# Flux pass of a four-layer graph network: one 512-column product in SBUF in place of eight 64-column products from PSUM

### What does this kernel compute?

```python
def _L2_gnn_ref(x, e, nvec, edge_index, ...):
    def _mlp(x, Wh, bh, Wo, bo, ln_w, ln_b):
        for i in range(Wh.shape[0]):
            x = jax.nn.relu(x @ Wh[i] + bh[i])
        x = x @ Wo + bo
        mu = jnp.mean(x, axis=-1, keepdims=True)
        var = jnp.var(x, axis=-1, keepdims=True)
        return (x - mu) * jax.lax.rsqrt(var + LN_EPS) * ln_w + ln_b
    x_send = x[src]
    x_recv = x[dst]
    ...
    flux_send = jnp.einsum('ecd,ed->ec', fs.reshape(n_e, c, SPACEDIM), nvec)
    flux_recv = jnp.einsum('ecd,ed->ec', fr.reshape(n_e, c, SPACEDIM), nvec)
    a_ws = _mlp((x_send + x_recv) * 0.5, a_Wh, a_bh, a_Wo, a_bo, a_ln_w, a_ln_b)
    flux = 0.5 * (flux_send + flux_recv) - 0.5 * a_ws * (x_send - x_recv)
    agg = jax.ops.segment_sum(flux, dst, num_segments=x.shape[0])
    return x + agg
```

### Which lines change?

Eight instructions on VectorE, each of which takes 64 columns of the network's output in PSUM times the root times 64 columns of fetched rows, become one on 512 columns. It reads the already scaled half of `out` in SBUF and the same fetched rows in SBUF, and so it needs `out` to be written first: a wait on VectorE's own semaphore `t_ready` stands ahead of it.

```diff
                         prior(v, v_ready, g, 1)
-                        for j in range(G):
-                            c = (j % UT) * P + (j // UT) * D
-                            ins = v.scalar_tensor_tensor(out=ub[:, j, :], in0=bank[ybank[g.slot(2)]][:, c:c + D],
-                                                         scalar=rstd[:, j:j + 1], in1=s.rows[g.slot(s.slots)][:, j, CM:CM + D],
-                                                         op0=ALU.mult, op1=ALU.mult)
+                        v.wait_ge(t_ready, done(g))
+                        ins = v.tensor_tensor(ub, out[:, :, D:2 * D], s.rows[g.slot(s.slots)][:, :, CM:CM + D], ALU.mult)
                         ins.then_inc(u_ready, 1)
                         v.wait_ge(u_ready, done(g))
                         v.wait_ge(f_ready, done(g))
```

### Where does the old version spend its time?

One profiled execution on the slowest core, in us unless ns is written; L12 is line 12 of the kernel. 1 busy time (PEld: TensorE's weight loads), 2 busy tenths in 40 slices (PEclk: granted clock), 3 DMA queues, 4 the chain that ended last, 5 costly groups with the idle time before them and its releaser, 6 DMA issues. The chain is left out here.

```text
span 2835.9 us, 50524 instructions
## 1 busy us (share of the span) xinstructions
PE 1909.5 (67%) x12996; PEld 1536.8 (54%) x13092; DVE 1726.2 (61%) x4717; ACT 1476.5 (52%) x6018; POOL 1530.9 (54%) x1612
## 2 busy tenths in 40 slices
PE   3666679983788888788888985555555555555552
PEld 2222259982576767667676775444444444444452
DVE  8999975764465655555655456555555555555534
ACT  2333320011575756665666552666666666666650
POOL 3000000012777777777777732777777777777740
PEclk8999999995898988997988795555555555555555
DMA  2000000013555555555555532222222222222210
GB/s 51 2 0 0 0 1 10 2 37 99 156 149 146 147 145 146 147 146 145 146 146 146 144 77 62 70 70 68 69 69 68 69 69 68 69 70 69 68 35 12
DMA packets 160293, 226.50 MB, mean 80 GB/s; under 512 B 85969, under 2 KB 121787, under 8 KB 160203
## 3 DMA queue, kind: packets, MB, share of 16 engines
q0 software_dynamic: 62720, 180.33, 24.0%
q1 hardware_dynamic: 95715, 44.28, 5.9%
q10 hardware_dynamic: 1768, 0.81, 0.1%
HBM read 215.83 MB, written 9.43 MB: 79 GB/s over the span
## 5 line engine op out<-in xcount | busy, mean ns | idle before, releaser
L2519 POOL DMA_INDIRECT mem<-rows_d,src_i x784 | 743.1, 948 | 256.7 <-issue 237.9
L2519 POOL DMA_INDIRECT mem<-kv_d,src_i x784 | 741.6, 946 | 253.3 <-issue 238.7
L3142 ACT ACTIVATE mem<-mem 128x16 f32<-128x16 f32 x3136 | 632.8, 293 | 3.2
L2771 ACT ACTIVATE mem<-psum,ab 128x512 f32<-128x512 f32 x294 | 201.2, 684 | 383.6 <-PE psum L2717 246.7
L3123 PE MATMUL psum<-ident,mem 8*128 8x8 f32 x784 | 183.2, 358 | 271.6 <-DVE mem L3058 271.6
L3123 PEld LDWEIGHTS psum<-ident,mem 8*128 8x128 f32 x784 | 173.9, 322 | 297.9 <-DVE mem L3058 297.9
L2743 PEld LDWEIGHTS psum<-mem 128*128 128x128 f32 x1568 | 279.5, 211 | 96.3 <-issue 88.1
L3035 DVE TENSOR_TENSOR mem<-psum,mem 128x512 f32<-128x512 f32 x98 | 67.8, 692 | 397.2 <-DMA mem<-kv_d,src_i 397.2
L1142 PE MATMUL psum<-mem 128*125 128x500 bf16 x784 | 209.3, 390 | 145.0 <-DVE mem L1129 122.0
L2717 PE MATMUL psum<-mem,abd 128*128 128x512 f32 x392 | 242.0, 702 | 92.6 <-ACT mem L2771 92.6
L1685 POOL MEMSET mem<- 128x6290 f32 x1 | 5.3, 5340 | 536.5 <-DVE xs L1436 536.5
(11 more groups left out here) (340 smaller groups left out, 3387.6 us busy)
## 6 DMA issues: line engine op xcount, KB each, us to landing
mem<-rel_d SPq DMA_DIRECT2D x392, 64.0 KB
mem<-rows_d,src_i POOLq DMA_INDIRECT x784
mem<-kv_d,src_i POOLq DMA_INDIRECT x784
win<-split_d SPq DMA_DIRECT2D x392, 7.5 KB
mem<-flag_d SPq DMA_DIRECT2D x196, 8.0 KB
split_d<-mem SPq DMA_DIRECT2D x12, 187.5 KB
rows_d<-agg SPq DMA_DIRECT2D x3, 627.0 KB
rows_d<-hid SPq DMA_DIRECT2D x3, 627.0 KB
```

Of the source, the lines that this page charges most:

```text
L2519: pool.indirect_dma_start(self.rows[u][:, j, 0:self.width], None, self.tab, bass.IndirectOffsetOnAxis(ap=src_i[:, c:c + 1], axis=0)).then_ ...
L2771: act.activation(to, z, ACT.Relu, bias=ab[:, i:i + 1]).then_inc(out, 1)
L3142: ins = act.activation(out[:, j, c], r[:, j, D + h * HD:D + (h + 1) * HD], ACT.Copy, scale=out[:, j, D + h:D + h + 1])
```

### How long did it take before?

| what | before |
|---|---|
| time, median of 3 runs | 2837.19 us (2836.71 to 2843.08) |
| profiled execution, its own time | 2838.1 us |
| span of the profile | 2835.9 us |
| TensorE matmul busy | 1909.5 us (67%) |
| VectorE busy | 1726.2 us (61%), 4717 instructions |
| ScalarE busy | 1476.5 us (52%) |
| GpSimd busy | 1530.9 us (54%), 1612 instructions |
| mean granted TensorE clock | 0.741 of full speed |

### What was expected?

The prediction took GpSimd's gathers to bound the flux pass; 2837.2 us less 0.8 for the last group plus 0.5 for lengthened gathers gave about 2837.0 us, range 2833.5 to 2841.5 us.

### Faster or slower?

New time over old: 1.0022, so close to no change.

| | before | after |
|---|---|---|
| median of 22 runs each | 2835.43 us | 2841.33 us |
| ratio to before, 95% interval | | 1.0022 (1.0014 to 1.0029) |
| span of the profile | 2835.9 us | 2843.9 us |
| VectorE busy | 1726.2 us, 4717 instructions | 1641.4 us, 4031 instructions |
| gathers of the flux pass, busy | 743.13 us, mean 948 ns | 748.97 us, mean 955 ns |

A forecast was written before the change was run, and what follows sets the result against it.

The forecast's parts named there:

- GpSimd's gathers bound the flux pass: Flux pass: 784 gathers, one every 1.254 us, so a group arrives every 10.0 us whatever VectorE does.
- VectorE's saving: VectorE, flux pass: busy time falls about 0.93 us a group, 91 us over 98 groups, nearly all becoming waiting for ScalarE.
- the last group: Chain after the last gather, through the last message to the last sums: the change saves about 0.8 us.
- The step that failed: Gathers of the flux pass: the new operation reads both inputs from SBUF and may lengthen a few, +0.5 us.
- The strongest counter-case: Flux pass: one gather a group held up 0.216 us, 21 us in all, time 2858 us; slower by over 0.3% given 0.06.
- The rival that fell: Flux pass: shorter VectorE work shifts the pipeline against row buffers and TensorE's clock; ratio 1.001 to 1.003, no chance given.

### Why was the prediction wrong?

**What was right.** The prediction said that GpSimd's gathers bound the flux pass, one every 1.25 us without pause, and that VectorE's saving would turn into a longer wait for ScalarE. Both hold: VectorE's busy time fell by 84.8 us (91 were forecast), the idle time ahead of the variance rose from 3.3 to 4.0 us a tick, and the gathers did not come faster for it. On the last group the way from the scaling to the addition became 0.74 us shorter (2.26 to 1.52 us, 0.8 forecast). The effect of that on the end can't be read from the profiles, since the time from the last gather of this pass to the first of the attention pass was 88.2 us before, 87.3 after, and 84.4 to 90.7 in the four other kernels that changed this product alone.

**The step that failed.** The prediction counted 0.5 us for gathers that the new operation lengthens, because it reads both inputs from SBUF. This was the right mechanism and the wrong size. The gathers' busy time rose from 743.13 to 748.97 us, 5.8 us where 0.5 was counted, and all of it on the engine that bounds the pass. With 0.7 us off for the last group this gives about 5 us; the medians differ by 5.9 us, ratio 1.0022 (1.0014 to 1.0029), which is 4.0 to 8.2 us. A change of about -0.3 us had been forecast, so the direction was wrong too. That 2841.33 us still lies inside the stated range, 2833.5 to 2841.5 us, is luck: the sum started from 2837.2 us, the median of 3 runs, and over 22 runs the old kernel's median is 2835.43, so the range lay 1.8 us too high.

**What the size could have been read from.** In the old kernel gathers already grew long beside two operations of VectorE. Timeline of the old kernel, each operation and the gather beside it (start us, us):

```profile
963.83 0.35 DVE L2548 TENSOR_SCALAR mem<-mem,third 128x512 bf16<-128x512 bf16 x1
963.93 1.07 POOL L2519 DMA_INDIRECT mem<-rows_d,src_i  x1 [0.30 <-issue]
...
1630.13 0.32 DVE L2553 TENSOR_TENSOR mem<-iota_l,dcol 128x160 f32<-128x160 f32 x1
1630.19 1.08 POOL L2519 DMA_INDIRECT mem<-rows_d,src_i  x1 [0.30 <-issue]
```

The one-hot table of 160 columns (line 2553, 0.32 us, both inputs in SBUF) lengthened 12 gathers, by up to 0.15 us: a gather started at 1630.19 us, 0.05 us after it, and took 1.08 instead of 0.95 us. The comparison on 512 columns of bf16 (line 2548) lengthened 6, by up to 0.13 us, and it has only one tensor as input. All 18 end 0.81 to 0.83 us after the operation's end. A gather of 0.95 us is thus held up if it starts at least 0.13 us before that end, and the earliest held one started 0.04 us after the one-hot table's start. For an operation of 0.69 us this leaves a stretch of 0.52 us. A gather starts every 1.25 us, so an estimated four groups of ten have one in that stretch, which loses 0.26 us on the mean: 0.1 us a group, some 10 us in all. The product did catch 39 gathers in 98 groups, but at 0.17 us on the mean, 6.6 us, because in this trace none started between 0.04 and 0.20 us after it, where the loss is greatest. The two older operations cost 0.9 us in this trace instead of 1.7.

**The main cause, shown.** The new product, which reads both inputs from SBUF, holds up GpSimd's gathers. With one product of the same length that reads PSUM instead of SBUF (and leaves out the root's factor), VectorE was as little busy (1639 us), the gathers took 742.4 us and the time was that of the old kernel, ratio 0.9999 (0.9987 to 1.0012). With three products that read SBUF the gathers took 757.2 us and the ratio was 1.0055 (1.0036 to 1.0074). In the changed kernel's timeline a gather that starts 0.37 us into the product takes 1.14 us instead of 0.95, and every gather that starts 0.2 to 0.55 us into the product ends 0.82 us after it; the next gathers follow at their usual distance. The Trainium skill says so in "SBUF — State Buffer", section "SBUF: two separate sides": VectorE and GpSimd share one pair of ports, and an operation of VectorE with two SBUF inputs takes it for itself against a GpSimd operation that reads SBUF. The trace agrees on that, with gathers of up to 1313 ns. By the same section of the Trainium skill whichever of the two starts first keeps the ports for its whole instruction; here that does not hold. A product that starts while a gather is under way takes its usual 0.69 to 0.70 us, and a gather that starts up to 0.04 us after a product keeps its time, while the product loses 0.07 us at most.

**The strongest counter-case** was this mechanism with a loss of 0.216 us in every group, the most that a gather showed before (1162 ns), 21 us in all. That row was misread: the gather of 1162 ns is the first of the pass, with no VectorE instruction beside it, and it takes 1162 ns in all six kernels. The most that an operation of VectorE cost a gather before was 0.149 us. The new product held up one gather by 0.37 us, more than the counter-case allowed, but only 39 gathers in 98 groups by more than 14 ns.

**The rival that fell.** In the profile after the change GpSimd also waited 6.3 us longer for a free row buffer, 4.5 us of it beyond the usual gaps, which looked like a second cause. It is not needed for the slower time: the kernel with three products from SBUF was 0.55% slower and the one with one from SBUF and two from PSUM 0.33%, and in both no gap between gathers is over 0.4 us. In the changed kernel the three waits that are longer than the usual gap lie between 745 and 771 us, where TensorE's granted clock was 0.62 of full speed against 0.89 in the old kernel and 1.00 in the four others, and two ticks took 12.7 and 14.8 us instead of 8.5 (in the old kernel one took 12.8). Over all runs the mean granted clock hardly differs, 0.749 in 22 runs after the change and 0.747 in 27 of the old kernel. The waits belong to this profile's difference, whose spans are 8.0 us apart where the medians differ by 5.9; how often other executions have such waits is not known.

**What stays open.** How much one such operation costs depends on where its start falls in the gathers' rhythm: 6.6 us of gathers held up by it after the change, 12.3 us with the same operation behind two products from PSUM, each in one profile. What sets that phase was not tried by itself. Nor was it tried why the comparison in bf16, with one tensor as input, holds gathers up as well.

### What carries over to other kernels?

When the bounding engine is GpSimd issuing gathers, look at every VectorE operation by where its inputs lie before looking at how long it takes: moving an input from PSUM to SBUF can lengthen the bounding engine even where VectorE itself has less to do. Price it by how often a gather starts inside the operation and how much is left of it then, from any operation that already lengthens gathers in the trace; here one of the two such operations had a single tensor as input. If two SBUF inputs can't be avoided, short operations cost the gathers less than one long one here: 2.4 us for eight of 64 columns, 6.6 us for one of 512, in one profile each. The times of these two kernels are not clear of each other, 1.0009 (0.9998 to 1.0020) and 1.0022 (1.0014 to 1.0029).

### What did the runs show of the hardware that was not expected?

- The exclusion is between parts of the two, not the wholes. A gather caught by the product ends 0.82 us after it, 0.13 us less than its own 0.95 us, so some 0.13 us of it must be done meanwhile. A gather that starts just before the product or within its first 0.04 us isn't held up; the product is, but by at most 0.07 us (0.76 instead of 0.69 us), and not by the 0.95 us of the gather.
- Every gather of over 960 ns of the six traces, but for the first of each pass and four others, ends 0.81 to 0.83 us after an instruction of VectorE: a product on 512 or 64 columns or the one-hot table, each with two inputs in SBUF, or the comparison in bf16 with one tensor as input.
- The hold ends with each instruction. With three products in a row, of 1.9 us together, no gather lost more than 1471 - 946 = 525 ns.
- Eight products on 64 columns with both inputs in SBUF took 1.17 us for one group in the stretch shown, against 1.62 us for eight that read PSUM. The latter also take the root as a factor, so the difference is not shown to be PSUM's alone.
